# A norm moved from VectorE to ScalarE with its statistics worked out for pairs of tiles, and an expert stage that computes its hidden values already turned, from weight slots

## The chip, the cores and the metric

The kernel runs on one core of a Trainium2 chip. The metric is the device time of one execution in microseconds, the median over several runs. A second number, the span of a profiled execution, runs from its first to its last instruction.

## The reference

A gated cross-attention layer over 8192 tokens (128 sequences of 64) of width 128, with 16 heads of 8, and behind it a mixture of 8 experts of which each token uses 2. All is float32.

```python
x = x + tanh(g_xattn) * attention(layernorm(x), ctx, ctx)     # rotary q and k, softmax over 64 keys
x = x + tanh(g_ffn)   * experts(layernorm(x))

# experts, for each token:
logits = xt @ gate_w.T + gate_b
top_v, top_i = top_k(logits, 2)
act = h0 * silu(h1)          # h0 = xt @ w0[e].T + b0[e], h1 = xt @ w1[e].T + b1[e], 256 wide
out_e = act @ w2[e].T + b2[e]
out = sum(softmax(top_v) * out_e of the two chosen)

def layernorm(x): return (x - mean(x)) / sqrt(var(x) + 1e-5)
```

## The kernel before

A tile is 128 tokens by 128 columns; there are 64. The program is written out engine by engine; semaphores order the engines, and nothing but the order of the code sets the order of the work on an engine.

**First loop: attention and routing.** It is a software pipeline. In step s each stage works on tile s minus its lag: NORM1 -1 (statistics of the first norm), XN 0 (normalized tile), TURN 1, VALUE 3, SCORE 6, PROB 7, BACK 8, WO 9 (the second residual, and the statistics of the second norm), XN2 10, GATE 11, TOP 12, ROUTE 15 and PLACE 16 (every fourth step, for four tiles), SCATTER 17. `steps` writes out the first 18 steps and the drain, with a loop of 8 steps between. In a step:

- SyncE loads x and ctx of a tile four tiles ahead and places the rotated keys (8 copies every second step); parts of the expert weights go in between, into SBUF.
- VectorE: rotary products (L974, L988, L1028), statistics (L983, L1012 for the first norm, L1069, L1077 for the second), the peaks of the scores (L995) and their subtraction (L1002), the top 8 (L999, L1007), the second norm's write (L1021), residual, logits, reciprocal and attention output, and every fourth step the routing.
- ScalarE: copies of transposed probabilities (L717, twice), of turned tiles (L721), of values (L727) and of the mix (L732), the first norm's write (L739), and the exponentials (L746, twice).
- TensorE: scores (L522), transposes of the exponentials (L536), the four turns (L548 to L556), values (L569), mix (L580), projections (L596), and the transposes and products of BACK, WO and GATE (L615 to L621), every fourth step rank products (L627 to L632). Score products of a tile wait until the scores of the tile before are subtracted.
- GpSimd: rotary additions (L856, L862), two indirect scatters of 128 rows (L821), every fourth step the shares (L870 to L877), the bias on x (L882), and `norms`: negated mean, variance plus eps, its power -0.5 (L841), and the shift of the first norm (L845). One call a step does the first norm of tile s+1 and the second of tile s-9, in two columns.

The statistics stand in rings of four tiles, `routed` in one of eight; a slot of `routed` is free once its scatters have landed.

**Between the loops** VectorE makes the list of blocks from the counts. A block is 128 rows of one expert; there are 136 places in the list. It writes each block's row and, per lap of 8 blocks, one word with eight base-8 digits, the experts.

**Second loop: the experts.** SyncE loads the rows of a block (L464) up to eight blocks ahead. Step k works, by lags, on rows transpose (0), hidden (1), activation (2), its transposes (3) and result (4). TensorE: L648 turns the rows, L656 the activation (two transposes), L665 the hidden values (one product with 512 columns), L681 the result (two products). Float32 products run in two passes, transposes in one. ScalarE copies both transposes (L758, L763), does silu (L771) and scales the result (L775). VectorE: L1148 and L1149 copy the row's target and weight, L1156 multiplies by silu, L1161 adds the hidden bias while it moves 512 columns out of PSUM, L1175 adds the result's bias. GpSimd scatters the result (L896). Weights and biases of all experts lie in SBUF; TensorE and VectorE find the expert's by digits of the lap's word, which they read from SBUF (`lap_word`), three words in 16 blocks.

**Last,** pairs of results are loaded, added to x and stored.

Of the kernel before, what the change touches and what calls it, by code (L numbers as in the profile page):

```python
# [16 lines left out]
F32 = mybir.dt.float32  # L17
# [26 lines left out]
NORM1, XN, TURN, VALUE, SCORE, PROB, BACK, WO, XN2, GATE, TOP, SCATTER = -1, 0, 1, 3, 6, 7, 8, 9, 10, 11, 12, 17  # L44
ROUTE, PLACE = 15, 16
# [5 lines left out]
ROWS_T, META, HIDDEN, GLU, ACT_T, RESULT = 0, 1, 1, 2, 3, 4  # L51
BLOCK_DRAIN = 4
# [33 lines left out]
def block_steps(engine, lap):  # L86


    def pair(ii, count):
        words = lap(ii, 8, ahead=True)  # L90
        lap(ii + 1, count, words)

    pair(0, 8)
    with engine.Fori(1, BLOCKS // 16) as jj:
        pair(2 * jj, 8)
    pair(BLOCKS // 8 - 1, BLOCK_DRAIN)

# [9 lines left out]

assert BLOCKS // 8 % 2 == 1


def flamingo_block(nc, a, out):
    with ExitStack() as ctx:
# [7 lines left out]
        rows_dram = nc.dram_tensor("rows_by_expert", [E * REGION + P, ROW], F32, kind="Internal").ap()  # L120
        result_dram = nc.dram_tensor("results_by_slot", [2 * TOKENS, D], F32, kind="Internal").ap()
# [23 lines left out]
        minus_half = sb("minus_half", [P, 2])  # L145
        minus_one = sb("minus_one", [P, 4])
        one = sb("one", [P, 4])
        eps = sb("eps", [P, 2])
# [6 lines left out]
        w01 = sb("w01", [P, E * 2 * H])  # L155
        b01 = sb("b01", [P, E * 2 * H])
        w2 = sb("w2_sb", [P, E * 2 * D])
        b2 = sb("b2_sb", [P, E * D])
# [4 lines left out]
        stats = sb("stats", [P, 4, 2, 6])  # L163
        mv = sb("mv", [P, 4, 2, 2])
        var_eps = sb("var_eps", [P, 4, 2])
        rstd = sb("rstd", [P, 4, 2])
        neg_mean = sb("neg_mean", [P, 4])
        shift1 = sb("shift1", [P, 4])
# [52 lines left out]
        place_value = sb("place_value", [P, 8])  # L221
        digits = sb("digits", [P, BLOCKS])
        lap_experts = sb("lap_experts", [P, BLOCKS // 8])
        lap_experts_i = sb("lap_experts_i", [P, BLOCKS // 8 + 1], I32)
        blk_row_i = sb("blk_row_i", [P, BLOCKS], I32)

# [3 lines left out]
        hid = sb("hid", [P, 2, 2 * H])  # L230
        silu = sb("silu", [P, 2, H])
        act_sb = sb("act_sb", [P, 2, H])
# [36 lines left out]
        x_in = [sem(f"x_in{i}") for i in range(4)]  # L269
# [32 lines left out]
        shift_done = sem("first_norm_shift_ready")  # L302
# [27 lines left out]
        h_done = sem("hidden_done")  # L330
        hb_done = sem("hidden_biased")
        silu_done = sem("silu_done")
        act_done = sem("act_done")
        at_done = sem("act_turned")
        at_ready = sem("act_t_ready")
# [11 lines left out]
        W_LOADS = 2  # L347
# [23 lines left out]
        def listed(engine, table, first, count, most):  # L371

            return list(nc.values_load_multi_w_load_instructions(
                table[0:1, bass.ds(first, count)], engines=(engine,), min_val=0, max_val=most)[1])

        def lap_word(engine, ii):

            return listed(engine, lap_experts_i, ii + 1, 1, E ** 8 - 1)[0]

        def last_and_this_lap(engine, ii):  # L380
            if isinstance(ii, int) and ii == 0:
                return None, lap_word(engine, ii)
            return listed(engine, lap_experts_i, ii, 2, E ** 8 - 1)

        def experts_near(words):

            before_lap, now = words

            def expert(i):
                word = now if i >= 0 else before_lap  # L390
                return word // E ** (i % 8) % E
            return expert


        @program.sync
        def _(sp):
# [34 lines left out]
            for k in range(LAP):  # L431
                load(0, k)
                place_keys(0, k)
# [813 lines left out]
```

## Time and profile before

| | us |
|---|---|
| median of 3 runs | 712.4 |
| lowest, highest | 711.5, 713.7 |
| the profiled execution's time | 713.8 |
| its span | 712.0 |

| engine | busy us | share of the span |
|---|---|---|
| TensorE (PE) | 579.2 | 81% |
| VectorE (DVE) | 581.7 | 82% |
| ScalarE (ACT) | 424.9 | 60% |
| GpSimd (POOL) | 479.8 | 67% |

The page of the profile cuts the span in 40 slices of 17.8 us. VectorE stands at 9 tenths through the first loop, TensorE in both loops. Between them is a valley of some 50 us in which GpSimd alone is well filled, and behind the second loop the DMA engines are at 9 tenths. The granted TensorE clock is 9 or more of 10 in both loops.

In the rows of the trace, start and duration come first, then engine, line of the code, operation, what it writes and reads, and in brackets how long the engine had been idle and what ended that. Operations of one engine overlap: the next starts a little before the end of the last. "PEld" is the load of a stationary operand.

### The profile page before, as it was taken

Reading aid. Unit: us, or ns where it says so; the run is one execution under the profiler, and the core shown is the slowest. Engines: PE = TensorE matmul, PEld = TensorE weight load, DVE = VectorE, ACT = ScalarE, POOL = GpSimd, SP = SyncE. Lnnn points to the kernel's source line nnn. Section 1 sums busy time; section 2 is a strip of 40 time slices with the busy share of each in tenths; the row PEclk is TensorE's granted clock in tenths of the full one; section 3 lists DMA queues with packets and bytes.
Section 4 is the critical chain, followed back from the end, with each engine's and each line's share of the span. In section 5 each row is a group of like instructions: output and inputs, shape, how many; then the busy total and the mean of one; then the engine's idle time right before and its main releaser. Section 6 shows DMA issues by size and latency. Waiting matters only on the chain.

```text
span 712.0 us, 22960 instructions
## 1 busy us (share of the span) xinstructions
PE 579.2 (81%) x5834; PEld 409.6 (58%) x5835; DVE 581.7 (82%) x1936; ACT 424.9 (60%) x1149; POOL 479.8 (67%) x767
## 2 busy tenths in 40 slices
PE   1889999989899898999986109999999999999400
PEld 0557776667666676666654005666666666676300
DVE  6569999999999999999996707887888887888442
ACT  1567777767677677777764006666666666666300
POOL 5644588888888888888888743555555555546465
PEclk9999999999999999999998559999999999999755
DMA  2221223223222232231110212222222222222299
GB/s 70 84 85 46 76 64 84 73 59 102 61 78 76 61 91 67 70 87 57 42 41 31 68 45 72 76 79 71 74 77 70 75 78 73 78 67 68 70 336 316
DMA packets 71905, 58.75 MB, mean 83 GB/s; under 512 B 13980, under 2 KB 63519, under 8 KB 71856
## 3 DMA queue, kind: packets, MB, share of 16 engines
q1 hardware_dynamic: 63152, 41.16, 20.9%
q0 software_dynamic: 8448, 16.93, 6.9%
q8 instruction: 23, 0.38, 0.2%
q14 instruction: 26, 0.21, 0.1%
q10 hardware_dynamic: 256, 0.07, 0.1%
HBM read 32.21 MB, written 22.23 MB: 76 GB/s over the span
## 4 chain that ended last, share of the span: by engine, by line
PE 36%; POOL 22%; issue 19%; DVE 11%; DMA 6%; SPq 2%; ACT 1%; POOLq 1%; ACTq 1%; DVEq 1%
PE ps L665 16%; POOL rows_by_expert L821 9%; PE ps L681 8%; POOL rstd L841 4%; PE ps L656 4%; DMA k_bd<-results_by_slot 3%; POOL x_sb L882 2%; PE ps L648 2%; DVE peak L995 2%; DMA rows_by_expert<-routed,place_i 2%; POOL share L872 1%; SPq L428 1%; DVE routed L1021 1%; DVE hid L1161 1%; PE ps L596 1%
## 5 line engine op out<-in xcount | busy, mean ns | idle before, releaser
L896 POOL DMA_INDIRECT results_by_slot<-yw,home_i x136 | 133.2, 980 | 117.0 <-issue 67.8
L821 POOL DMA_INDIRECT rows_by_expert<-routed,place_i x128 | 130.1, 1017 | 33.6 <-issue 31.2
L665 PE MATMUL ps<-w,rows_t 128*128 x272 | 144.8, 614 | 0.0
L681 PEld LDWEIGHTS ps<-w_sb,act_t 128*128 128x128 f32 x544 | 81.8, 191 | 64.1 <-issue 61.5
L771 ACT ACTIVATE silu<-hid 128x256 f32<-128x256 f32 x136 | 56.7, 417 | 82.2 <-DVE hid L1161 77.9
L1161 DVE TENSOR_TENSOR hid<-ps,b 128x512 f32<-128x512 f32 x136 | 93.9, 690 | 7.3 <-PE ps L665 2.4
L717 ACT COPY probs_t<-ps 128x512 f32<-128x512 f32 x128 | 68.9, 589 | 38.1 <-PE ps L536 31.3
L522 PE MATMUL ps<-k_bd,q_rot 64*64 64x512 f32 x512 | 69.7, 612 | 24.3 <-DVE probs L1002 20.2
L536 PEld LDWEIGHTS ps<-ident,probs 128*128 128x128 f32 x512 | 54.9, 141 | 53.0 <-issue 33.7
L681 PE MATMUL ps<-w_sb,act_t 128*128 x544 | 82.9, 275 | 0.0
L746 ACT ACTIVATE probs<-probs 128x512 f32<-128x512 f32 x128 | 73.2, 619 | 12.0 <-DVE probs L1002 9.8
L1002 DVE TENSOR_TENSOR probs<-ps,peak 128x1024 f32<-128x1024 f32 x64 | 78.4, 1224 | 0.2
L995 DVE TENSOR_REDUCE peak<-ps 128x16 f32<-128x1024 f32 x64 | 77.4, 1210 | 0.0
L596 PE MATMUL ps<-turned,kq_by_dim 128*128 128x256 f32 x256 | 74.2, 413 | 2.2 <-ACT turned L721 1.8
L1156 DVE TENSOR_TENSOR act_sb<-hid,silu 128x256 f32<-128x256 f32 x136 | 57.9, 426 | 20.3 <-ACT silu L771 16.3
L536 PE MATMUL ps<-ident,probs 128*128 128x128 f32 x512 | 70.6, 281 | 1.0 <-ACT probs L746 0.9
L648 PE MATMUL ps<-ident,rows 128*128 128x128 f32 x136 | 38.2, 281 | 31.7 <-DMA rows<-rows_by_expert 26.1
L841 POOL TENSOR_TENSOR rstd<-var_eps,minus_half 128x2 f32<-128x2 f32 x74 | 53.1, 718 | 5.8
L721 ACT COPY turned<-ps 128x512 f32<-128x512 f32 x74 | 44.5, 601 | 19.4 <-PE ps L556 10.9
L656 PE MATMUL ps<-ident,act_sb 128*128 128x128 f32 x272 | 52.9, 276 | 0.8 <-DVE act_sb L1156 0.8
L775 ACT ACTIVATE yw<-y_sb,weight 128x128 f32<-128x128 f32 x136 | 52.6, 387 | 1.1 <-DVE y_sb L1175 0.9
L974 DVE TENSOR_TENSOR rope_mul<-ps,by_dim 128x512 f32<-128x512 f32 x64 | 44.1, 689 | 11.0 <-PE ps L596 8.9
(139 smaller groups left out, 1229.3 us busy)
## 6 DMA issues: line engine op xcount, KB each, us to landing
rows<-rows_by_expert SPq DMA_DIRECT2D x136, 65.0 KB, 1.8
k_bd<-results_by_slot SPq DMA_DIRECT2D x16, 512.0 KB, 5.0
x_sb<-in_x SPq DMA_DIRECT2D x64, 64.0 KB, 2.4
ctx_in<-in_ctx SPq DMA_DIRECT2D x64, 64.0 KB, 2.3
k_bd<-k_rot SPq DMA_DIRECT2D x256, 16.0 KB
out<-x_sb SPq DMA_DIRECT2D x16, 256.0 KB, 4.4
results_by_slot<-yw,home_i POOLq DMA_INDIRECT x136
w<-in_w SPq DMA_DIRECT2D x8, 256.0 KB
```

Of the source, the lines that this page charges most:

```text
L536: last = nc.tensor.transpose(pt_ps[:, u, j * P:(j + 1) * P], probs[:, r, u, 2 * j:2 * j + 2, :].rearrange("p h k -> p (h k)"), ident[:])
L596: last = nc.tensor.matmul(proj_ps[:, 256 * turn:256 * turn + 256], w[:, turn, :], turned[:, r:r + 2, src, :], start=True, stop=True)
L656: last = nc.tensor.transpose(ps[:, 4 + r, c * P:(c + 1) * P], act_sb[:, r, c * P:(c + 1) * P], ident[:])
L665: nc.tensor.matmul(ps[:, r, :], rows_t[:, r, :], w01[:, bass.ds(hidden_at, 2 * H)], start=True, stop=True).then_inc(h_done, 1)
L681: last = nc.tensor.matmul(ps[:, 6 + r, 0:D], act_t[:, r, c, :], w2[:, bass.ds(result_at + c * D, D)], start=(c == 0), stop=(c == 1))
L746: nc.scalar.activation(v, v, ACT.Exp, scale=SCALE).then_inc(exp_done, 1)
L821: nc.gpsimd.indirect_dma_start(out=rows_dram, out_offset=bass.IndirectOffsetOnAxis(ap=place_i[:, r, slot:slot + 1], axis=0), in_=routed[:, ...
L841: nc.gpsimd.tensor_tensor(rstd[:, r, :], var_eps[:, r, :], minus_half[:], ALU.pow).then_inc(rstd_done, 1)
L896: nc.gpsimd.indirect_dma_start(out=result_dram, out_offset=bass.IndirectOffsetOnAxis(ap=home_i[:, r, :], axis=0), in_=yw[:, r, :], in_offs ...
L995: nc.vector.tensor_reduce(peak[:, r], v, AX.X, ALU.max).then_inc(peak_done, 1)
L1002: nc.vector.tensor_tensor(probs[:, r], v, peak[:, r].unsqueeze(3).to_broadcast([P, 2, 8, S]), ALU.subtract).then_inc(shifted, 1)
L1161: nc.vector.tensor_tensor(hid[:, r, :], ps[:, r, :], b01[:, bass.ds(hidden_at, 2 * H)], ALU.add).then_inc(hb_done, 1)
```

## The change

Two parts, both in one edit.

**The norms.** The second norm's write goes from VectorE to ScalarE, as an activation with the reciprocal deviation as scale and the shift as bias, for both copies of the tile. `norms` on GpSimd runs every second step, for two tiles and both norms at once (four columns), and makes both shifts. For that NORM1's lag becomes -3 and all lags from XN2 on grow by one; SCATTER is 18. Rings of statistics have eight tiles. SyncE loads x up to eight tiles ahead.

**The expert stage.** The two halves of the hidden values are computed with the weights as stationary operand and the turned rows as moving one, in four products of 128 columns. They come out turned, so the activation needs no transpose. Silu reads PSUM, with its bias as a column; VectorE adds the other bias and multiplies in one operation per half. The lags become ROWS_T 0, HIDDEN 1, GLU 2, RESULT 3. All weights and biases of an expert are first gathered in DRAM (`wall_dram`, 900 values a partition); each of eight slots in SBUF (`wall`) gets a copy of them when its expert differs from that of the block eight places before. One word a block in the list holds row, expert and that flag; SyncE alone reads it. Orders in a step: TensorE row transpose, result, hidden; ScalarE row copy, scaling, silu; VectorE target and weight, activation, result's bias.

```diff
-NORM1, XN, TURN, VALUE, SCORE, PROB, BACK, WO, XN2, GATE, TOP, SCATTER = -1, 0, 1, 3, 6, 7, 8, 9, 10, 11, 12, 17
-ROUTE, PLACE = 15, 16
+NORM1, XN, TURN, VALUE, SCORE, PROB, BACK, WO, XN2, GATE, TOP, SCATTER = -3, 0, 1, 3, 6, 7, 8, 9, 11, 12, 13, 18
+ROUTE, PLACE = 16, 17
...
-ROWS_T, META, HIDDEN, GLU, ACT_T, RESULT = 0, 1, 1, 2, 3, 4
-BLOCK_DRAIN = 4
+ROWS_T, META, HIDDEN, GLU, RESULT = 0, 1, 1, 2, 3
+BLOCK_DRAIN = 3
+WALL = 2 * H + 2 * D + D + 4
...
+                code = listed(mybir.EngineType.SP, blk_row_i, 8 * lap, 8, 16 * E * REGION + 15,
...
+                for k in range(8):
+                    if again:
+                        sp.wait_ge(weight_done, 8 * lap + k - 7)
+                    sp.dma_start(rows[:, k, :], rows_dram[bass.ds(code[k] // 16, P), :]).then_inc(r_in[k], 16)
+                    if again:
+                        sp.wait_ge(yb_done, 8 * lap + k - 7)
+                    sp.dma_start(wall[:, k, :], wall_dram[bass.ds(code[k] // 2 % 8 * P, P), :],
+                                 cond=code[k] % 2).then_inc(wall_in[k], 16)
...
-                    nc.tensor.matmul(ps[:, r, :], rows_t[:, r, :], w01[:, bass.ds(hidden_at, 2 * H)],
-                                     start=True, stop=True).then_inc(h_done, 1)
...
+                    pe.wait_ge(rt_ready, j + 1)
+                    pe.wait_ge(wall_in[q], 16 * (ii + (k - HIDDEN) // 8) + 16)
+                    if block_runs(ii, k, HIDDEN + 2):
+                        pe.wait_ge(act_done, j - 1)
+                    for w, done in ((1, h1_done), (0, h0_done)):
+                        for c in range(2):
+                            last = nc.tensor.matmul(ps[:, 2 * r + w, c * P:(c + 1) * P],
+                                                    wall[:, q, w * H + c * P:w * H + (c + 1) * P],
+                                                    rows_t[:, r, :], start=True, stop=True)
+                        last.then_inc(done, 1)
...
+                if runs(ii, k, XN2):
+                    t = tile(ii, k, XN2)
+                    r = (k - 1) % 8
+                    q = (k - XN2) % 8
+                    act.wait_ge(shift_done, LAP // 2 * ii + (k - 1) // 2 + 2)
+                    if runs(ii, k, XN2 + 8):
+                        act.wait_ge(scat[q], 32 * rounds(ii, k, XN2, 8))
+                    nc.scalar.activation(routed[:, q, :, 0:D], x[:, t, :].unsqueeze(1).to_broadcast([P, 2, D]), ACT.Identity,
+                                         bias=shift[:, r, 1:2], scale=rstd[:, r, 1:2]).then_inc(xn2_ready, 1)
...
+                    for c in range(2):
+                        nc.scalar.activation(silu[:, r, c, :], ps[:, 2 * r + 1, c * P:(c + 1) * P], ACT.Silu,
...
-                if runs(ii, k, NORM1) or runs(ii, k, WO):
+                if k % 2 == 0 and (runs(ii, k, -2) or runs(ii, k, WO + 1)):
                     norms(ii, k)
...
-                    nc.vector.tensor_scalar(routed[:, q, :, 0:D], x[:, t, :].unsqueeze(1).to_broadcast([P, 2, D]),
-                                            mv[:, r, 1, 0:1], rstd[:, r, 1:2], ALU.subtract, ALU.mult).then_inc(xn2_ready, 1)
...
+                    for c in range(2):
+                        last = nc.vector.scalar_tensor_tensor(
+                            act_t[:, r, c, :], ps[:, 2 * r, c * P:(c + 1) * P], wall[:, (k - GLU) % 8, WALL - 4 + c:WALL - 3 + c],
+                            silu[:, r, c, :], ALU.add, ALU.mult)
+                    last.then_inc(act_done, 1)
```

How the work stands in a row then. In these rows, the line of the code comes first (of the kernel that is shown: the same code has other line numbers in the changed one), then the operation, what it writes and reads, and its shape; ISA and REGISTER_ALU are waits and reckoning of the engine's own.

ScalarE, a step of the first loop, before:

```order
L721 COPY turned<-ps 128x512
L727 COPY v_bd<-ps 64x16x8 x2
L732 COPY mixed<-ps 128x256
L736 REGISTER_ALU
L738 REGISTER_ALU
L739 ISA
L739 ACTIVATE xn<-x_sb,shift,rstd 128x128
L743 REGISTER_ALU
L746 ACTIVATE probs<-probs 128x512 x2
```

and changed:

```order
L702 COPY turned<-ps 128x512
L708 COPY v_bd<-ps 64x16x8 x2
L713 COPY mixed<-ps 128x256
L717 ISA
L719 REGISTER_ALU
L720 ISA
L720 ACTIVATE xn<-x_sb,shift,rstd 128x128
L728 ISA
L729 ISA
L729 ACTIVATE routed<-x_sb,shift,rstd 128x2x128
L733 REGISTER_ALU
L736 ACTIVATE probs<-probs 128x512 x2
```

The second norm's write stands between the first norm's and the exponentials.

GpSimd, in the first loop from one bias addition to a rotary addition two steps on, before:

```order
L882 TENSOR_TENSOR x_sb<-x_sb,alike 128x128
L830 REGISTER_ALU
L833 TENSOR_TENSOR neg_mean<-mv,minus_one 128x1
L836 REGISTER_ALU
L838 REGISTER_ALU
L839 TENSOR_TENSOR var_eps<-mv,eps 128x2
L841 TENSOR_TENSOR rstd<-var_eps,minus_half 128x2
L845 TENSOR_TENSOR shift<-neg_mean,rstd 128x1
L853 REGISTER_ALU
L855 REGISTER_ALU
L856 TENSOR_TENSOR k_rot<-rope_sum,kb_tab 128x256
```

and changed:

```order
L845 TENSOR_TENSOR k_rot<-rope_sum,kb_tab 128x256
L812 DMA rows_by_expert<-routed,place_i 66688x130 x2
L870 REGISTER_ALU
L871 ISA
L871 TENSOR_TENSOR x_sb<-x_sb,alike 128x128
L848 ISA
L851 TENSOR_TENSOR q_part<-rope_mul,qb_tab 128x256
L812 DMA rows_by_expert<-routed,place_i 66688x130 x2
```

The norms have left the odd steps: behind the bias addition the next step's rotary addition follows. In even steps they have four columns each.

VectorE, a block of the second loop, before:

```order
L1148 CAST home_i<-rows 128x1
L1149 COPY weight<-rows 128x1
L1155 REGISTER_ALU
L1156 TENSOR_TENSOR act_sb<-hid,silu 128x256
L1161 ISA
L1161 TENSOR_TENSOR hid<-ps,b 128x512
L1167 ISA
L1169 ISA
L1174 REGISTER_ALU
L1175 ISA
L1175 TENSOR_TENSOR y_sb<-ps,b_sb 128x128
```

and changed:

```order
L1127 CAST home_i<-rows 128x1
L1128 COPY weight<-rows 128x1
L1133 ISA
L1137 SCALAR_TENSOR_TENSOR act_t<-ps,wall,silu 128x128 x2
L1146 TENSOR_TENSOR y_sb<-ps,wall 128x128
```

ScalarE there, changed:

```order
L752 COPY rows_t<-ps 128x128
L756 ACTIVATE yw<-y_sb,weight 128x128
L765 ACTIVATE silu<-ps,wall 128x128 x2
```

The hidden bias has left VectorE as an operation of its own, and the scaling stands ahead of the silus, where it stood behind the one silu.

## Rows read from the trace of the kernel before

**Rows 1.** Busy us (instructions) by stretch, granted clock, DMA share, GB/s.

```profile
76.00:354.00 278.00, 258.63 (x3589) 190.25 (x3590) 273.02 (x916) 202.07 (x461) 233.63 (x438) 1.00 0.26 73
...
422.00:671.00 249.00, 234.93 (x1224) 159.82 (x1224) 196.27 (x680) 157.51 (x545) 133.11 (x136) 0.98 0.26 71
671.00:712.00 41.00, 0.00 (x0) 0.00 (x0) 12.71 (x16) 0.00 (x0) 20.91 (x17) 0.50 0.89 307
```

**Rows 2.** Timeline of VectorE: peak subtraction, steps 15 and 64.

```profile
79.28 1.22 DVE L1002 TENSOR_TENSOR probs<-ps,peak 128x1024 f32<-128x1024 f32 x1
...
353.87 1.23 DVE L1002 TENSOR_TENSOR probs<-ps,peak 128x1024 f32<-128x1024 f32 x1
```

**Rows 3.** Timeline of GpSimd in the first loop.

```profile
205.66 0.96 POOL L821 DMA_INDIRECT rows_by_expert<-routed,place_i  x1 [0.30 <-issue]
...
207.06 0.19 POOL L833 TENSOR_TENSOR neg_mean<-mv,minus_one 128x1 f32<-128x1 f32 x1
...
207.48 0.72 POOL L841 TENSOR_TENSOR rstd<-var_eps,minus_half 128x2 f32<-128x2 f32 x1
...
208.51 0.73 POOL L862 TENSOR_TENSOR q_part<-rope_mul,qb_tab 128x256 f32<-128x256 f32 x1
...
222.21 1.04 POOL L872 TENSOR_TENSOR share<-odds,minus_one 128x4 f32<-128x4 f32 x1
...
227.83 0.96 POOL L821 DMA_INDIRECT rows_by_expert<-routed,place_i  x1 [0.30 <-issue]
```

**Rows 4.** Timeline of TensorE and ScalarE where TensorE sets the pace.

```profile
66.78 1.09 PE L536 MATMUL ps<-ident,probs 128*128 128x128 f32 x8
...
70.58 1.14 ACT L746 ACTIVATE probs<-probs 128x512 f32<-128x512 f32 x2
...
71.84 1.09 PE L536 MATMUL ps<-ident,probs 128*128 128x128 f32 x8
```

**Rows 5.** Chain of work that ended last: start, us, what.

```profile
481.73 0.97 PE ps L665 x2
...
509.82 0.97 PE ps L665 x2
```

**Rows 6.** Timeline of one block in the second loop, all engines.

```profile
438.95 0.27 PE L648 MATMUL ps<-ident,rows 128*128 128x128 f32 x1
...
439.41 0.28 DVE L1175 TENSOR_TENSOR y_sb<-ps,b_sb 128x128 f32<-128x128 f32 x1
...
439.53 0.42 ACT L771 ACTIVATE silu<-hid 128x256 f32<-128x256 f32 x1 [0.49 <-DVE hid L1161]
439.61 0.14 DVE L1148 CAST home_i<-rows 128x1 int32<-128x1 f32 x1
...
439.71 0.19 PEld L681 LDWEIGHTS ps<-w_sb,act_t 128*128 128x128 f32 x1 [0.24 <-issue]
439.85 0.39 ACT L775 ACTIVATE yw<-y_sb,weight 128x128 f32<-128x128 f32 x1
...
439.98 0.42 DVE L1156 TENSOR_TENSOR act_sb<-hid,silu 128x256 f32<-128x256 f32 x1 [0.17 <-ACT silu L771]
440.14 0.61 PE L681 MATMUL ps<-w_sb,act_t 128*128 x4
...
440.14 0.24 ACT L758 COPY rows_t<-ps 128x128 f32<-128x128 f32 x1
...
440.58 0.27 PE L648 MATMUL ps<-ident,rows 128*128 128x128 f32 x1
```

**Rows 7.** Groups of instructions, 100 to 400 us: busy us, mean ns.

```profile
L1021 DVE TENSOR_SCALAR routed<-x_sb,mv,rstd 128x256 f32 (+1 forms) x55 | 28.7, 521 | 8.6 <-DMA rows_by_expert<-routed,place_i 6.7 <-POOL rstd L841 1.8
...
L739 ACT ACTIVATE xn<-x_sb,shift,rstd 128x128 f32 (+1 forms) x45 | 22.2, 494 | 24.1 <-POOL shift L845 23.8
```

**Rows 8.** Timeline of GpSimd at the end of the second loop.

```profile
670.12 0.98 POOL L896 DMA_INDIRECT results_by_slot<-yw,home_i  x1 [0.30 <-issue]
```

**Rows 9.** DMA issues: KB each, median us to landing.

```profile
k_bd<-results_by_slot SPq DMA_DIRECT2D x16, 512.0 KB, 5.0
```

More of the change, by code:

```diff
@@ L86, in block_steps @@
 def block_steps(engine, lap):
[L89 to L96, printed above, removed]
+    lap(0, 8)
+    with engine.Fori(1, BLOCKS // 8) as ii:
+        lap(ii, 8)
+    lap(BLOCKS // 8, BLOCK_DRAIN)
 def block(ii, k, lag):
@@ L268, in flamingo_block @@
         setup_done = sem("setup_done")
-        x_in = [sem(f"x_in{i}") for i in range(4)]
+        x_in = [sem(f"x_in{i}") for i in range(8)]
         c_in = [sem(f"ctx_in{i}") for i in range(4)]
@@ L369, in all_counted, with listed @@
             return values
-        def listed(engine, table, first, count, most):
+        def listed(engine, table, first, count, most, safe=None):
             return list(nc.values_load_multi_w_load_instructions(
[L374 to L392, printed above, removed]
+                table[0:1, bass.ds(first, count)], engines=(engine,), min_val=0, max_val=most,
+                skip_runtime_bounds_check_because=safe)[1])
         @program.sync
@@ L431, in _ @@
             for k in range(LAP):
-                load(0, k)
+                load_x(0, k)
+                if k < 4:
+                    load_ctx(0, k)
+            for k in range(LAP):
+                if k >= 4:
+                    load_ctx(0, k)
+                load_x(1, k)
                 place_keys(0, k)
-            for part in range(4):
+            for part in range(3):
                 load_expert(0, part)
-            with sp.Fori(1, E) as ii:
+            with sp.Fori(1, E - 1) as ii:
                 for k in range(LAP):
-                    load(ii, k)
+                    load_ctx(ii, k)
+                    load_x(ii + 1, k)
                     place_keys(ii, k)
                     load_expert(ii, k)
+            for k in range(LAP):
+                load_ctx(E - 1, k)
+                place_keys(E - 1, k)
+                load_expert(E - 1, k)
             for k in range(0, 6, 2):
@@ L458, in load_blocks @@
             def load_blocks(lap, again):
-                for quad in (0, 4):
-                    at = listed(mybir.EngineType.SP, blk_row_i, 8 * lap + quad, 4, E * REGION)
-                    for k in range(quad, quad + 4):
-                        if again:
-                            sp.wait_ge(weight_done, 8 * lap + k - 7)
-                        sp.dma_start(rows[:, k, :], rows_dram[bass.ds(at[k - quad], P), :]).then_inc(r_in[k], 16)
+                code = listed(mybir.EngineType.SP, blk_row_i, 8 * lap, 8, 16 * E * REGION + 15,
+                              "the list is made from counts of rows on the chip, 128 to a block, clamped to the last expert")
+                for k in range(8):
[6 more added lines that the diff above has]
+                                 cond=code[k] % 2).then_inc(wall_in[k], 16)
             load_blocks(0, False)
@@ L636, in _, with block_step @@
             steps(pe, step)
[L639 to L642 removed]
+            def block_step(ii, k):
                 if block_runs(ii, k, ROWS_T):
@@ L709, in _ @@
             act.wait_ge(setup_done, 1)
+            act.wait_ge(b_turned, 1)
+            nc.scalar.copy(b01_cols[:], ps[:, 0, 0:4 * E]).then_inc(b_cols_done, 1)
             def step(ii, k):
@@ L899, in block_step, with lap @@
                         oob_is_err=False).then_inc(y_out[r], 16)
-            def lap(ii, count, words=None, ahead=False):
+            def lap(ii, count):
                 for k in range(count):
```

290 lines of the change are left out of this document (122 added, 168 removed).

## The prediction, made before the changed kernel was run

> **What bounds the kernel now.** I read the busy times by stretch first [rows 1]. The attention and routing loop (76 to 354 us), its drain (to 422) and the expert loop (to 671) carry the change; the 41 us behind, which add the results, are not touched.
>
> In the first loop VectorE is busy 273.0 of 278 us and TensorE 258.6, so I asked what one step costs. VectorE's subtraction of the peak, once a step, starts at 79.28 and 49 steps later at 353.87: 274.59 / 49 = 5.604 us [rows 2]. GpSimd is as full: between second scatters four steps apart, with one routing group among them, are 227.83 - 205.66 = 22.17 us, 5.54 a step, and it waits there for no other engine [rows 3]. TensorE, where nothing holds it, needs 5.06 us from one set of score transposes to the next (66.78 to 71.84) [rows 4]; rank products come on top every fourth step, and its busy time is 258.6 / 49.6 steps = 5.21, ends counted double. I take 5.15. So GpSimd (5.54) and VectorE stand together in front, and the step is 0.06 above the fuller one.
>
> In the expert loop the hidden product of one place in the list comes back 16 blocks later after 28.09 us (481.73 to 509.82), 1.756 a block [rows 5]. Within it a block takes 1.63 us on TensorE, from row transpose to row transpose (438.95 to 440.58) [rows 6]: four passes of the result take 0.44 (440.14 to 440.58), 0.11 each; the row transpose and the two of the activation are three passes like them, 0.33; 0.86 is left for the hidden product. The other 28.09 - 16 x 1.63 = 2.0 us are the reads of a list word. ScalarE and VectorE form a second ring there, a little shorter.
>
> **Part 1, the norms.** VectorE loses the write of the normalized rows, 0.52 us on average [rows 7]: 5.60 - 0.52 = 5.08 a step. The second wait ahead of each aggregation costs no engine time as long as GpSimd, whose reads it protects, keeps up: the ring is eight deep instead of four.
>
> GpSimd: the norms of a tile take 207.06 to 208.51, 1.45 us, of which the power of two columns is 0.72; the power of four columns, in the routing, is 1.04 [rows 3]. A pair therefore costs 1.45 + 0.32 = 1.77, 0.89 a tile: 5.54 - 0.56 = 4.98 us. The other three operations have four columns instead of one or two and are taken as unchanged.
>
> ScalarE gains an activation of 256 columns with a scale and a bias column. The same form with 128 columns is 0.494 [rows 7]; 128 columns more cost at most silu 256 less copy 128, 0.42 - 0.24 = 0.18 [rows 6]. I take 0.10: 0.6 us, 0.5 from start to start. It stands ahead of the exponentials, for which TensorE's next transposes wait. Where TensorE sets the pace, the two exponentials start at 70.58 and take 1.14, so the first ends about 71.2; the transposes start at 71.84 [rows 4]: 0.6 us of cover for 0.5. If GpSimd is late, or a scatter has not landed (ScalarE now waits for the ring slot, with the exponentials and the next copies queued behind), that cover is gone and each 0.1 us shows.
>
> TensorE is then late next, at 5.15, and with the 0.06 of before the step is about 5.20: 49 x (5.20 - 5.604) = -19.8 us. Bounds: 5.10 (-24.7) and 5.45, where ScalarE's chain takes back over half (-7.5). The path behind the norm is one step deeper, and GpSimd, with all scatters to issue, sets the pace of the drain: two scatters more there, at 0.96 + 0.30 us [rows 3], +2.5. The two new steps in front hold statistics alone, and x arrives a lap earlier: 0 for both (+1 to -3). **Part 1: -17 us.**
>
> **Part 2, the expert stage.** TensorE drops the two activation transposes and the word reads; its hidden product becomes eight passes of 128 columns with weights of their own, the form of the four in 0.44: 13 x 0.11 = 1.43 us a block. The load of the weights lies beside the passes there.
>
> But another ring now decides. VectorE does the activation of block k-1 and then the bias of result k-2; ScalarE scales result k-2 and then does the silu of k. So silu(k-1), activation(k-1), y(k-2), yw(k-2), silu(k) is one full turn for each block. Its length [rows 6]: two activations and y are three operations of 128 columns with a PSUM input. y takes 0.28 and its follower starts 0.20 behind it (439.41, 439.61), so 0.20 + 0.20 + 0.28 = 0.68. The way to the other engine is 0.03 (silu ends 439.95, activation 439.98), twice 0.06. Scaling to next start 0.29 (439.85 to 440.14). Each silu has 128 columns from PSUM and a bias column: the plain copy of that size from PSUM is 0.24, the scaling of 128 from SBUF, with a scale column, 0.39. I take 0.35, nearer to the one with a column operand, and 0.26 to the start of the second, since followers start about 0.09 before an end. 0.68 + 0.06 + 0.29 + 0.26 + 0.35 = 1.64, say 1.65 us. Bounds: silus like the copy 1.44, silus like the 128-column norm of [rows 7] (0.40 + 0.494) 1.92.
>
> These rows show that a column operand costs ScalarE time. The Trainium skill (ScalarE: Activation LUTs, What ACT_TABLE_LOAD costs) puts it at about 93 ns a pointer operand on 186 ns and 0.833 ns a column; a silu would be 0.386, the ring 1.71, the time 689 us. The 128-column rows agree with it (0.39 for one operand, 0.494 for two); the input from PSUM is why I stay below.
>
> 136 x (1.65 - 1.756) = -14.4 us. GpSimd can follow: its last scatter starts 0.30 behind the end of one of 0.98, 1.28 a block [rows 8]. SyncE issues two copies a block, five steps ahead.
>
> The weights now come by slot and expert, at most 8 x 8 = 64 copies of 128 x 900 x 4 B = 461 KB. The last stretch moves 307 GB/s [rows 1], so a copy fills the DMA engines for 1.5 us; a block's other traffic takes 0.26 x 1.756 = 0.46. In the eight blocks from a change of expert on, 1.96 us of transfers meet blocks of 1.65: 2.5 us of lag. The lead is 5 x 1.65 = 8.3 us, less about 5.0 to land, as for the 512 KB chunks [rows 9]. It is just hidden; without that cover 2.5 us would show at each of seven changes, +17. Ahead of the first block the copy shows, +1.5; the end is one block step shorter, -1. **Part 2: -14 us.** The copies to DRAM and the bias columns lie under the first loop, where DMA is at 0.26; VectorE's list lies under the last scatters as before.
>
> **Sum.** -17 - 14 = -31. The profiled execution spans 712.0 us and took 713.8; it becomes 681 and 683. The median of the runs is 712.4, 1.4 below, so I predict 681.
>
> **Rivals.**
> A. The ring comes out at its lower bound and TensorE (1.43) sets the pace, 1.47 a block: 136 x -0.286 = -39; 712.4 - 17 - 39 = 656. For it: the PSUM copy of 0.24. Against it: the bias column. 12%.
> B. Slower: the same ring at its upper bound, 1.92: +22 against -17, 718 us. It takes back all of part 1 from 1.756 + 17/136 = 1.88 us a block on. For it: the only row with a bias column is the one of 0.494. Against it: that row has a scale column too and reads SBUF. 8%.
> C. ScalarE's chain (its copies, the new activation, the exponentials, TensorE's transposes) or GpSimd's pair of norms, which comes in every second step, binds the first loop at 5.45: -5 instead of -17, 693. For it: 0.1 us of slack. Against it: before, the chain had the wait for the first norm in it, which now comes two tiles earlier. 11%.
> D. The condition doesn't save the transfer: 136 copies at 1.96 us a block set the pace, +28 - 17, 723 (2%). Or the lag at expert changes shows, +17 - 31, 698 (3%).
> E. The short passes are paced by loads that lie behind one another, 0.19 us each as the single one ahead of the four passes (439.71) [rows 6] and not 0.11: 13 x 0.19 = 2.47 a block, +97 - 17, 792. Against it: four passes with four loads in 0.44. 2%. The Trainium skill (TensorE: Matmul & The Clock Gate, Back-to-back issue gap) has 81 ns for a product of 128 columns and 131 for one of 512, so that four short ones cost 2.5 times the long one; with 0.11 and 0.43 a pass here, this trace doesn't agree.
>
> **How the numbers follow.** The forecast (both parts work, 665 to 700) has 62%, A 12, B 8, C 11, D 5, E 2. The range of 657 to 704 takes in the forecast, C, the lag of D and the near part of A; what is left out is about 20%. Faster by over 0.3%, about 2 us and the least that can be told from no change: 62 + 12 + 11 + 3, and 1 of B: 0.89. Within 0.3%: 0.02. Slower: the rest of B, the first half of D, and E: 0.09.
>
> **What would show it.** In the profile after: peak subtractions 5.2 us apart; no 128x256 write on VectorE, one of 0.6 on ScalarE; a power of four columns at 1.04, half as often; score products that wait less for the shifted scores. In the expert loop a block each 1.65 us with no pause every 16, TensorE with 0.2 us of gap a block, silus of 0.35 that start when the scaling ahead of them is through. Weight copies in bursts of eight with TensorE not waiting for them. It is wrong if TensorE waits for weights, if a silu is over 0.45, or if the score products' place is taken by waits for exponentials or copies.

## The result, and the profile after

| | before | after |
|---|---|---|
| median, us | 713.3 | 708.5 |
| lowest, highest | 711.5, 713.8 | 708.0, 710.4 |
| span of the profiled execution | 712.0 | 708.5 |

The ratio is 0.9942, 95% interval 0.9922 to 0.9962. The kernel became 5 us faster where 31 were forecast; 708.5 lies above the range. The stages say where it went. The busy times by stretch, columns as in [rows 1], the stretches moved to the stages of this kernel:

```profile
76.00:341.00 265.00, 258.84 (x3608) 191.10 (x3607) 256.24 (x870) 222.83 (x515) 211.41 (x341) 1.00 0.24 68
410.00:668.00 258.00, 235.53 (x1768) 203.23 (x1768) 126.55 (x680) 147.61 (x545) 133.60 (x136) 0.98 0.57 182
668.00:708.50 40.50, 0.00 (x0) 0.00 (x0) 12.80 (x16) 0.00 (x0) 20.79 (x16) 0.50 0.92 311
```

In the first loop TensorE is now the fullest engine (258.8 of 265 us). VectorE is relieved by 0.40 us a step (256.24 us over 50.2 steps, after 273.02 over 49.6) and stands right behind it, and GpSimd is relieved too. In the expert stage VectorE has 126.6 us of work where it had 196.3, and the stage is longer all the same. TensorE's first row transposes (timeline), and SyncE's first load of results in this kernel and, below it, in the kernel before:

```profile
413.47 0.48 PE L644 MATMUL ps<-ident,rows 128*128 128x128 f32 x1 [25.54 <-DMA rows<-rows_by_expert]
415.67 0.48 PE L644 MATMUL ps<-ident,rows 128*128 128x128 f32 x1 [1.73 <-DMA rows<-rows_by_expert]
```

```profile
668.18 1.76 SPq L476 DMA_DIRECT2D k_bd<-results_by_slot  x4
```

```profile
672.33 1.77 SPq L479 DMA_DIRECT2D k_bd<-results_by_slot  x4
```

Before, the first transpose stood at 425.94. So the way up to the experts is 12.5 us shorter (17 forecast), the expert stage is 254.7 us instead of 246.4, 8.3 longer (14 less forecast), and the rest 0.6 longer: -3.5 in all.

**First loop.** Peak subtractions of steps 15 and 64 [rows 2]; the power on four columns and on the routing's four [rows 3]; and the two norm writes of ScalarE as groups of 100 to 400 us [rows 7]:

```profile
79.64 1.22 DVE L989 TENSOR_TENSOR probs<-ps,peak 128x1024 f32<-128x1024 f32 x1
...
338.19 1.22 DVE L989 TENSOR_TENSOR probs<-ps,peak 128x1024 f32<-128x1024 f32 x1
```

```profile
206.87 1.04 POOL L832 TENSOR_TENSOR rstd<-var_eps,minus_half 128x4 f32<-128x4 f32 x1
...
221.19 1.04 POOL L861 TENSOR_TENSOR share<-odds,minus_one 128x4 f32<-128x4 f32 x1
```

```profile
L729 ACT ACTIVATE routed<-x_sb,shift,rstd 128x256 f32 (+1 forms) x56 | 33.2, 593 | 10.0 <-DMA rows_by_expert<-routed,place_i 6.1 <-POOL shift L835 3.8
...
L720 ACT ACTIVATE xn<-x_sb,shift,rstd 128x128 f32 (+1 forms) x45 | 22.3, 496 | 0.0
```

The step is 258.55 / 49 = 5.277 us. TensorE's waits of 100 to 330 us, in the kernel before and, below it, in this one (us in total, times, longest):

```profile
PE ps L522 <- DVE probs L1002: 15.9, 25, 1.0
```

```profile
PE ps L521 <- DVE probs L989: 2.5, 7, 0.5
PE ps L535 <- ACT probs L736: 2.2, 6, 0.5
```

The wait for VectorE's subtraction is nearly gone. As much again is now a wait for ScalarE's exponentials, which was not there before; together it is 4.7 us in 43.6 steps, 0.11 a step. The drain, from step 64 to the first row transpose, is 75.3 us where it was 72.1.

**Expert stage.** A stretch of it, the timelines of ScalarE, VectorE and TensorE (the last line is cut off by the end of the stretch; before, see [rows 6]):

```profile
611.50 0.61 ACT L765 ACTIVATE silu<-ps,wall 128x128 f32<-128x128 f32 x2
...
612.98 0.40 ACT L756 ACTIVATE yw<-y_sb,weight 128x128 f32<-128x128 f32 x1 [0.71 <-DVE y_sb L1146]
613.28 0.61 ACT L765 ACTIVATE silu<-ps,wall 128x128 f32<-128x128 f32 x2
```

```profile
612.14 0.61 DVE L1137 SCALAR_TENSOR_TENSOR act_t<-ps,wall,silu 128x128 f32<-128x128 f32 x2 [0.86 <-ACT silu L765]
612.66 0.28 DVE L1146 TENSOR_TENSOR y_sb<-ps,wall 128x128 f32<-128x128 f32 x1
```

```profile
611.56 1.06 PE L667 MATMUL ps<-rows_t,wall 128*128 128x128 f32 x8
612.45 0.27 PE L644 MATMUL ps<-ident,rows 128*128 128x128 f32 x1
612.80 0.71 PE L653 MATMUL ps<-wall,act_t 128*128 128x128 f32 x4
613.35 0.50 PE L667 MATMUL ps<-rows_t,wall 128*128 128x128 f32 x3
```

One turn, silu to silu, is 613.28 - 611.50 = 1.78 us; over 112 row transposes the mean is 1.801, with 0.09 more once a lap. Read it as the prediction's ring, the chain of operations that each have to wait for the one before and that leads back to its own start: silus 0.61, way 0.03, activations 0.52 (612.14 to 612.66), y 0.28, way 0.04, scaling 0.30. ScalarE waits 0.71 for y, VectorE 0.86 for the silu, and TensorE fits its 13 passes in between. All terms are as forecast but one: the activations take 0.52 where 0.20 + 0.20 was put. The groups of the page:

```profile
L1137 DVE SCALAR_TENSOR_TENSOR act_t<-ps,wall,silu 128x128 f32<-128x128 f32 x272 | 82.9, 346 | 120.5 <-ACT silu L765 113.8
...
L756 ACT ACTIVATE yw<-y_sb,weight 128x128 f32<-128x128 f32 x136 | 54.6, 402 | 99.6 <-DVE y_sb L1146 72.3
...
L765 ACT ACTIVATE silu<-ps,wall 128x128 f32<-128x128 f32 x272 | 82.6, 353 | 0.6 <-PE ps L667 0.6
```

### The profile page after: what moved, and what is told of

The parts are those of the page before. It is cut to its first block and busy times, and to the rows that moved or that the text cites. A ratio compares the mean times of both kernels' runs of the same rounds, so it can differ in the third digit from the quotient of the medians.

```text
span 708.5 us, 23356 instructions
## 1 busy us (share of the span) xinstructions
PE 578.0 (82%) x6379; PEld 451.6 (64%) x6379; DVE 490.3 (69%) x1863; ACT 441.1 (62%) x1215; POOL 449.5 (63%) x643
## 5 line engine op out<-in xcount | busy, mean ns | idle before, releaser
L1137 DVE SCALAR_TENSOR_TENSOR act_t<-ps,wall,silu 128x128 f32<-128x128 f32 x272 | 82.9, 346 | 120.5 <-ACT silu L765 113.8
L812 POOL DMA_INDIRECT rows_by_expert<-routed,place_i x128 | 127.0, 992 | 36.9 <-issue 32.8
L667 PE MATMUL ps<-rows_t,wall 128*128 128x128 f32 x1088 | 145.4, 277 | 0.0
L667 PEld LDWEIGHTS ps<-rows_t,wall 128*128 128x128 f32 x1088 | 134.1, 194 | 0.0
L756 ACT ACTIVATE yw<-y_sb,weight 128x128 f32<-128x128 f32 x136 | 54.6, 402 | 99.6 <-DVE y_sb L1146 72.3
L653 PE MATMUL ps<-wall,act_t 128*128 128x128 f32 x544 | 96.6, 300 | 13.0 <-DVE act_t L1137 6.3
L653 PEld LDWEIGHTS ps<-wall,act_t 128*128 128x128 f32 x544 | 71.4, 191 | 44.2 <-DVE act_t L1137 31.6
L765 ACT ACTIVATE silu<-ps,wall 128x128 f32<-128x128 f32 x272 | 82.6, 353 | 0.6 <-PE ps L667 0.6
L752 ACT COPY rows_t<-ps 128x128 f32<-128x128 f32 x136 | 35.7, 263 | 29.7 <-PE ps L644 29.7
L595 PEld LDWEIGHTS ps<-turned,kq_by_dim 128*128 128x128 f32 x256 | 44.3, 193 | 12.3 <-issue 1.9
```

The source lines that it names most:

```text
L595: last = nc.tensor.matmul(proj_ps[:, 256 * turn:256 * turn + 256], w[:, turn, :], turned[:, r:r + 2, src, :], start=True, stop=True)
L653: last = nc.tensor.matmul(ps[:, 6 + r, 0:D], act_t[:, r, c, :], wall[:, q, 2 * H + c * D:2 * H + (c + 1) * D], start=(c == 0), stop=(c == 1))
L667: last = nc.tensor.matmul(ps[:, 2 * r + w, c * P:(c + 1) * P], wall[:, q, w * H + c * P:w * H + (c + 1) * P], rows_t[:, r, :], start=True, ...
L765: nc.scalar.activation(silu[:, r, c, :], ps[:, 2 * r + 1, c * P:(c + 1) * P], ACT.Silu, bias=wall[:, (k - HIDDEN) % 8, WALL - 2 + c:WALL - ...
L812: nc.gpsimd.indirect_dma_start(out=rows_dram, out_offset=bass.IndirectOffsetOnAxis(ap=place_i[:, r, slot:slot + 1], axis=0), in_=routed[:, ...
L1137: last = nc.vector.scalar_tensor_tensor(act_t[:, r, c, :], ps[:, 2 * r, c * P:(c + 1) * P], wall[:, (k - GLU) % 8, WALL - 4 + c:WALL - 3 + c],
```

## The experiments

My theory after this reading: the expert stage is paced by the ring silu, activation, y, scaling, silu, too long by VectorE's activations. Rivals: the transfers (weights, rows, scatters) pace it, or TensorE's own sequence. A mean block below is the time from one row transpose of TensorE to the next, taken from the 17th to the 129th and divided by 112. The runs are told in the order of the argument.

**1 and 2. Each part alone.** The kernel before with the edits of the norms only (`norms`, L729, the rings of eight, the x loads), and with those of the expert stage only.

> The norm part alone, on the expert stage of before. The split of the two traces by stage gives the norm part -12.4 us up to the first row transpose and the expert part +8.3 up to the first load of results. If the parts add, this kernel takes 713.3 - 12.4 = 700.9 us (699 to 703), with the step of the first loop at 5.28 us and the block of the expert stage at 1.756. Rival: the two parts disturb each other (the eight further copies of weights into device memory, the wider setup, the changed list), so that the norm part alone is worth the 17 us that were forecast, and the kernel comes to 696 us with a step near 5.20.

Measured 699.9 us, ratio 0.9831 (0.9815 to 0.9848), step 5.26, first row transpose at 413.05: the norm part is worth 12.5 us, as the stages of the whole say, so nothing of it depends on the other.

> The expert part alone, on the norms of before. If the parts add: 713.3 + 8.9 = 722 us (720 to 724), the step of the first loop 5.60 us, the block 1.80. Rival (the parts disturb each other): 713 us or less, with a block nearer to the 1.65 us that were forecast.

Measured 736.7 us, ratio 1.0349 (1.0332 to 1.0367). The mean block is the same 1.80, but the step of the first loop is (367.17 - 78.71) / 49 = 5.887 instead of 5.604. Neither case foresaw that. VectorE's timeline there, the page's instruction queue q14, and the same queue between 145 and 330 us alone (packets, MB, share):

```profile
139.72 0.69 DVE L936 TENSOR_TENSOR rope_mul<-ps,by_dim 128x512 f32<-128x512 f32 x1 [3.06 <-issue]
142.03 1.23 DVE L957 TENSOR_REDUCE peak<-ps 128x16 f32<-128x1024 f32 x1 [1.43 <-issue]
```

```profile
q14 instruction: 41, 0.34, 0.2%
```

```profile
q14 instruction: 16, 0.13, 0.3%
```

The same pair of waits without a releaser comes again at 188.5 and 238.0: once in each pass of the loop, at its first operation.

**5. The expert part alone, eight memsets put back.**

```diff
+            for i in range(8):
+                nc.vector.memset(filler[:, i:i + 1], 0.0).then_inc(filled, 1)
```

> The expert part alone took 736.7 us where the parts' sum gave 722. In its trace the step of the first loop is 5.887 us (5.604 before), and VectorE stands 3.0 us at the first operation of each pass of the loop and 1.4 us at the peak search behind it with no releaser in the trace (0.4 us before), while the instruction queue q14 moved 41 pieces of 16 KB (26 before, 21 in the changed kernel). The expert part takes eight memsets out of VectorE's setup, ahead of that loop. This kernel puts eight memsets of a scratch tile back there, and changes nothing else. Theory (where VectorE's loop lies in the pieces of its program decides how often it is fetched): q14 back to about 26 pieces, the step at 5.60, the kernel 713.3 + 8.9 = 722 us (720 to 724). Rival (the copies of weights into device memory delay the loop's data or instructions): unchanged, 736 us, step 5.89.

Measured 722.6 us, ratio 1.0131 (1.0112 to 1.0150), step 5.619. The queue, and VectorE at the head of a pass:

```profile
q14 instruction: 22, 0.17, 0.1%
```

```profile
137.24 0.69 DVE L940 TENSOR_TENSOR rope_mul<-ps,by_dim 128x512 f32<-128x512 f32 x1 [0.44 <-issue]
```

Eight instructions that do nothing made the kernel 14 us faster. Between 145 and 330 us, where the queue moved 16 pieces above, it moves none here. So the place of VectorE's loop in its program cost 14 us, and the expert part itself +9.5, near the 8.9 that the stages gave. The Trainium skill (Runtime: NRT & Kernel Launch, Instruction fetch mechanics) has the cause that fits: instructions come in blocks of 16 KiB, two are held, and a taken branch to one that isn't held waits for its fetch. That the pieces inside the loop and the waits come and go together agrees with it. The pieces are of 8 KB by the line of the page (0.34 MB in 41), not of 16 as the expectation above says. Which address decided stays open.

**3. The silu ahead of the scaling.** In ScalarE's `block_step`, nothing else:

```diff
-                if block_runs(ii, k, RESULT):
-                    ... nc.scalar.activation(yw[:, (k - RESULT) % 8, :], y[:, (k - RESULT) % 2, :], ACT.Copy, ...
                 if block_runs(ii, k, HIDDEN):
                     ... nc.scalar.activation(silu[:, r, c, :], ps[:, 2 * r + 1, c * P:(c + 1) * P], ACT.Silu, ...
+                if block_runs(ii, k, RESULT):
+                    ... nc.scalar.activation(yw[:, (k - RESULT) % 8, :], y[:, (k - RESULT) % 2, :], ACT.Copy, ...
```

> In the changed kernel's expert stage ScalarE does the silu of block k-1 ahead of the scaling of block k-3, nothing else is moved. Theory (ring): each block waits once round silu, activation, y, scaling, silu, 1.80 us. With the two exchanged the way back to the silu spans two blocks, so the ring asks only 0.9 us of a block, and the next limit is TensorE's own 13 passes, 13 x 0.11 = 1.43 us plus gaps: 1.43 to 1.60 a block, 136 x (1.80 - 1.50) = -41 us, the kernel 658 to 682 us, about 668. Rival 1 (the copies of weights and the transfers of rows pace the stage): the block stays at 1.80 and the kernel at 708. Rival 2 (TensorE's own sequence, its latencies between results and hidden products included, takes 1.7 or more): 695 us or above.

Measured 669.4 us, ratio 0.9397 (0.9381 to 0.9412). TensorE's timeline, its share of 450 to 600 us (columns as in [rows 1]), and what it waits for from 430 to 620 (us in total, times, longest):

```profile
560.80 0.27 PE L644 MATMUL ps<-ident,rows 128*128 128x128 f32 x1
560.91 0.61 PE L653 MATMUL ps<-wall,act_t 128*128 128x128 f32 x4
561.36 1.06 PE L667 MATMUL ps<-rows_t,wall 128*128 128x128 f32 x8
562.25 0.27 PE L644 MATMUL ps<-ident,rows 128*128 128x128 f32 x1
```

```profile
450.00:600.00 150.00, 149.07 (x1320) 147.44 (x1319) 95.76 (x502) 108.28 (x406) 98.14 (x101) 1.00 0.63 202
```

```profile
PE ps L644 <- DMA rows<-rows_by_expert: 1.8, 3, 0.9
PE ps L653 <- DVE act_t L1137: 0.8, 1, 0.8
```

A block is 1.45 us, 13 passes and 0.02, in the mean 1.491. ScalarE now starts a block's silus without waiting for the y of two blocks before, so that one turn of the ring spans two blocks. Two blocks of code exchanged on one engine are worth 39 us. Both rivals are out. No version that does the whole computation was faster, and it beats both kernels; runs 9 and 10 end 1 to 2 us lower, but leave work out.

**6. The other way to cut the ring.** `y` and `yw` with lag 4 instead of 3, and on VectorE `y` ahead of the activation.

> The changed kernel with VectorE's y and ScalarE's scaling one block later (block k-4 at step k) and y ahead of the activation on VectorE. This is another way to cut the same ring: y of block k-4 no longer stands behind the activation of block k-2. Theory (ring): a block falls to TensorE's own pace, 1.45 us as in the run with the silu ahead of the scaling (one in 1.49 in the mean), so the kernel takes 669 us (666 to 673). Rival (the exchange on ScalarE helped for another reason, for example because PSUM or the buffer of y came free sooner): the block stays over 1.6 us and the kernel over 690 us.

Measured 670.8 us, ratio 0.9401 (0.9385 to 0.9416), block 1.45, mean 1.501. The ring it is.

**4. The size of the term.** VectorE's activations leave out the first bias, and with it the column operand and its addition.

```diff
-  nc.vector.scalar_tensor_tensor(act_t[:, r, c, :], ps[...], wall[:, q, WALL - 4 + c:...], silu[:, r, c, :], ALU.add, ALU.mult)
+  nc.vector.tensor_tensor(act_t[:, r, c, :], ps[...], silu[:, r, c, :], ALU.mult)
```

> The two activations of VectorE multiply the hidden product by the silu without adding the first bias (the bias b0 is left out of the computation), so that a scalar_tensor_tensor with a column of 128 x 1 becomes a plain tensor_tensor of the same 128 columns. Theory (ring, the mis-sized term): one of them took 0.346 us in the trace where y, a tensor_tensor of equal size, takes 0.28, and the second starts 0.26 behind the first where 0.20 was forecast; two spacings shrink by 0.06 each, so a block takes 1.80 - 0.12 = 1.68 us and the kernel 708.5 - 136 x 0.12 = 692 us (690 to 695). Rival (the form of the instruction costs nothing, the column of 0.26 is PSUM's or the block is paced elsewhere): 708 us, unchanged.

Measured 694.0 us, ratio 0.9738 (0.9722 to 0.9754), block 1.678. The group, and VectorE's timeline:

```profile
L1137 DVE TENSOR_TENSOR act_t<-ps,silu 128x128 f32<-128x128 f32 x272 | 66.4, 286 | 118.6 <-ACT silu L765 112.4
```

```profile
609.83 0.49 DVE L1137 TENSOR_TENSOR act_t<-ps,silu 128x128 f32<-128x128 f32 x2 [0.86 <-ACT silu L765]
610.23 0.28 DVE L1145 TENSOR_TENSOR y_sb<-ps,wall 128x128 f32<-128x128 f32 x1
```

y now starts 0.40 behind the first activation, the 0.20 + 0.20 of the prediction, where it was 0.52; the group's mean is 286 ns instead of 346. The form with the column operand costs VectorE 0.06 us an instruction, 0.12 a block, and the block shrinks by just that. Whether the column or the addition that goes with it is what costs, this run doesn't part.

**9. The same edit where the ring is cut.**

> The kernel with the silu ahead of the scaling (669.4 us), and the first bias b0 left out of the computation as in the run before, which was worth 14.5 us in the ring. Theory (the ring has gone, TensorE's 13 passes bound a block at 1.45 us): the shorter activation buys nothing, 669 us (667 to 670), block 1.45 to 1.49. Rival (the instruction's form costs on VectorE wherever it stands, and VectorE is still on the path): 655 us.

Measured 668.3 us, ratio 0.9386 (0.9372 to 0.9401), mean block 1.489: 1 us for what was worth 14.5 in the ring.

**7. Every block copies its weights.** `blk_new` compares `blk_em` with itself for equality, so that the condition of the copy is always true from the second lap on.

> The changed kernel with the condition always true from the second lap on: each of the 136 blocks copies its 450 KB of weights, not 64. Theory (in the changed kernel the copies lie beside the ring and cost nothing while a slice of the span moves up to 335 GB/s): 450 + 65 + 64 KB a block at 270 to 300 GB/s (the slices of the trace in which copies run) take 2.0 to 2.2 us, more than the ring's 1.80, so the block becomes 2.1 us and the kernel 708.5 + 128 x 0.3 = 747 us (735 to 765), with TensorE waiting for the DMA of weights. Rival (copies are never the bound at 1.8 us a block): 708 us, and then the condition buys nothing here.

Measured 709.2 us, ratio 0.9937 (0.9919 to 0.9955): the rival was right. The stretch 450 to 650 us of this run and of the changed kernel:

```profile
450.00:650.00 200.00, 190.49 (x1448) 164.28 (x1447) 103.06 (x555) 118.95 (x447) 109.20 (x112) 1.00 0.99 333
```

```profile
450.00:650.00 200.00, 190.27 (x1447) 164.07 (x1446) 103.00 (x556) 119.00 (x446) 109.03 (x111) 1.00 0.56 176
```

The DMA engines go from 0.56 to 0.99 and no block is longer (mean 1.797). My 270 to 300 GB/s were rates of slices in which copies ran only part of the time, no ceiling. At 1.80 us a block the condition buys nothing.

**11. The same, ring cut.**

> The kernel with the silu ahead of the scaling, and the weights copied for every block. In the changed kernel the copies of every block cost nothing at 1.80 us a block, at up to 355 GB/s in a slice. Theory (the transfers have a ceiling of their own near 330 to 350 GB/s, which the slower block hid): 579 KB a block x 1.024 / 340 GB/s = 1.74 us, so the block grows from 1.49 to 1.74 and the kernel to 669.4 + 128 x 0.25 = 701 us (690 to 712): here the condition pays. Rival (transfers never bind): 669 us.

Measured 685.2 us, ratio 0.9626 (0.9611 to 0.9641), mean block 1.625.

```profile
450.00:620.00 170.00, 164.03 (x1358) 154.59 (x1359) 102.06 (x522) 114.20 (x419) 102.89 (x105) 1.00 1.02 364
```

Here the transfers bind, and the condition is worth 16 us. The ceiling is 364 GB/s, above the 340 I took: 592 thousand bytes (579 KB x 1.024) at 364 are 1.63 us, the block measured. The Trainium skill (DMA: Bandwidth & Descriptors, Specifications) puts the limit of HBM for a core at about 358 GB/s; the 364 of this trace, which hold reads and writes, lie 2% above it. That it is this limit that binds here is not shown.

**10. Two of 13 passes left out.**

> The kernel with the silu ahead of the scaling, and the second of the two result products left out of the computation: two of TensorE's 13 fp32 passes a block go. Theory (TensorE is the bound, each pass 0.11 us): the block falls from 1.45 to 1.23 us, unless ScalarE's copy, two silus and scaling (0.26 + 0.61 + 0.40 = 1.27 us at most) or GpSimd's scatter (0.98 + 0.30 = 1.28 us) stand next, so 1.23 to 1.28, and the kernel 669.4 - 136 x 0.19 = 643 us (638 to 650). Rival (the 1.45 us are a chain over engines, not TensorE's own work): above 655 us.

Measured 667.0 us, ratio 0.9360 (0.9338 to 0.9383). The block is 1.23 us where no weights are copied, as expected, but up to 3.0 us, for as many as five blocks in a row, while a burst of copies runs, and 1.471 in the mean. TensorE's waits of 430 to 620 us, and one of them:

```profile
PE ps L644 <- DMA rows<-rows_by_expert: 19.3, 30, 1.5
```

```profile
559.92 0.33 PE L644 MATMUL ps<-ident,rows 128*128 128x128 f32 x1 [1.50 <-DMA rows<-rows_by_expert]
562.02 0.33 PE L644 MATMUL ps<-ident,rows 128*128 128x128 f32 x1 [0.65 <-DMA rows<-rows_by_expert]
```

So this expectation was missed, and by the kernel's time alone its rival (above 655) would stand; the steady block of 1.23 says otherwise. TensorE's passes are the bound of a steady block, and the bursts of eight copies, with rows queued behind them, stand right next to it. My expectation summed steady blocks and forgot the bursts.

**12. Rows ahead of weights in the first lap.**

> The kernel with the silu ahead of the scaling, and in the first lap each block's weights are issued behind the rows of the next block. In the trace of the changed kernel the second block's rows landed 2.2 us behind the first's, queued behind the first 450 KB of weights, and the first hidden product waited for the second transpose. Theory (rows behind weights hold the start): 0.5 to 1.5 us less, 668.3 us (667.8 to 669.0). Rival (the first hidden product waits for its 450 KB anyway): no change or up to 0.5 us more.

Measured 669.4 us, ratio 0.9400 (0.9387 to 0.9413), against 669.4: nothing. The second transpose comes 0.69 us behind the first instead of 2.45, the third 3.85 behind that. The first hidden product waits for its weights anyway:

```profile
414.85 2.05 PE L672 MATMUL ps<-rows_t,wall 128*128 128x128 f32 x8 [1.54 <-DMA wall<-weights_by_expert]
```

**8. The second norm back on VectorE, pairs kept.** L729 becomes a `tensor_scalar` of VectorE.

> The changed kernel with the second norm's scaling back on VectorE, as a tensor_scalar by the paired columns; the norms worked out in pairs of tiles stay. Theory (VectorE was the bound of the first loop before, and the gain of the norm part is the 0.43 us that left it): VectorE gets its 0.43 us back, of which the pairs give nothing back, step 5.28 + 0.33 = 5.60 us, the kernel 708.5 + 62 x 0.33 = 728 us (722 to 732). Rival (the gain came from the pairs, which take 0.5 us a step off GpSimd): the step stays near 5.30 and the kernel at 710 us.

Measured 725.1 us, ratio 1.0164 (1.0147 to 1.0181), inside the range, but by another sum: the step is (348.64 - 79.39) / 49 = 5.495, and the drain is 79.6 us instead of 75.3. TensorE waits again for VectorE (100 to 330 us):

```profile
PE ps L521 <- DVE probs L980: 10.7, 25, 0.9
```

Of the step's 0.33 us the move to ScalarE brings 0.22. The other 0.11 lie in the very write that was moved back: over 100 to 400 us it takes 405 ns in the mean, where [rows 7] has 521.

```profile
L1002 DVE TENSOR_SCALAR routed<-x_sb,rstd,shift 128x256 f32 (+1 forms) x56 | 22.7, 405 | 14.1 <-DMA rows_by_expert<-routed,place_i 9.5 <-POOL shift L826 4.6
```

In the kernel before, two of these writes, the first of them started with GpSimd's rotary addition at 208.51 [rows 3]:

```profile
208.53 0.86 DVE L1021 TENSOR_SCALAR routed<-x_sb,mv,rstd 128x256 f32 x1
...
219.79 0.38 DVE L1021 TENSOR_SCALAR routed<-x_sb,mv,rstd 128x256 f32 x1
```

Of the 64 writes of that kernel 21 have a rotary addition of GpSimd beside them and take 0.71 us in the mean, the other 43 take 0.40; in this run only one of 64 falls together with one. So the norm's write cost VectorE 0.52 and not 0.40 where GpSimd's additions fell together with it, and with the norms in pairs (or the other lags, which were not parted from them) they no longer do. That the one makes the other long is read from the traces; no run moves such an addition alone. With the longer drain these 0.11 are eaten up: without the expert part's 9.5 this kernel would by that sum be at 715.6, no faster than before.

## Why the prediction was wrong, step by step

It forecast -31 us; the spans say -3.5. The 27 us between them, from the largest:

- **The ring's two activations (20.5 us with what goes with them).** The step that failed is "two activations and y are three operations of 128 columns with a PSUM input ... 0.20 + 0.20 + 0.28 = 0.68". y is a tensor_tensor; the activation also adds a bias column, and takes 0.26 from start to start, so the sum is 0.26 + 0.26 + 0.28 = 0.80. The prediction gave such a column a price on ScalarE, in the silu, and none on VectorE. Run 4 takes the column and its addition away and gives 0.12 us a block back. The mean block is 1.801 where 1.65 was forecast, 0.15 more: 0.12 of the activations, and the rest of scaling and ways (0.37 for 0.35) and the pause once a lap. Over 136 blocks that is 20.5 us. It lies between the forecast and rival B, whose bound of 1.92 was put on the silus; they were right at 0.353.
- **The step, 5.277 for 5.20 (3.8 us).** TensorE is busy 258.84 of 265 us, 5.15 a step, as taken. The term that was too small is the 0.06 of waiting on top, carried over from before: it is 0.12. The waits of the trace account for it, half for VectorE's subtraction and half for ScalarE's exponentials, which now have the norm's write ahead of them; which of the two would have to go first, no run shows. VectorE's relief, GpSimd's power of four at 1.04 and ScalarE's 0.593 for the write were as forecast. The Trainium skill's rule that the prediction named for a column operand (ScalarE: Activation LUTs, What ACT_TABLE_LOAD costs) gives 186 + 213 + 2 x 93 = 585 ns for that write, and the trace agrees; for the silu from PSUM its 386 ns are 33 too many.
- **Ends (3 us).** The drain is +3.2 for +2.5; start and end of the expert stage +2.1 for +0.5, the last stretch +0.6 for 0. The second rows lie behind the first weights (413.47, 415.67), but run 12 shows that the weights themselves are what is waited for.

What held is that a ring over ScalarE and VectorE takes TensorE's place, its way through the engines, and that TensorE's floor is 1.43. Runs 3, 6 and 9 show it at 1.45. Behind the first block no weights are waited for, which held too, with far more room than my working gave: "1.96 us of transfers meet blocks of 1.65" rested on 307 GB/s, and the engines carried 333 at 1.80 us a block without loss. Rival D, 136 copies that set the pace, is out at this block time (run 7); with the ring cut such copies do set it, at 1.63 us a block (run 11). Rivals A, C and E did not occur. Of the three signs named as fatal two did not come, and the third came in part: the score products' wait gave place to one for exponentials, but of 0.05 us a step. The large miss sat in a term that no sign watched, as VectorE's own operations were not on the list.

The larger miss is one of reading. The prediction named the ring, priced it above TensorE's floor by 0.2 us a block, and took it as given. Its order is written in the code, and one exchange removes it.

## What to carry to other kernels

When two engines hand work back and forth, write down the ring in full and ask how many blocks it spans; an operation that belongs to an older block and stands ahead of the newest one's in an engine's order makes it span one instead of two. Here that order was worth 39 us, three times what the norm part brings. Give an operation that reads and adds an extra column its own price on every engine, read the price of an operation together with what runs beside it on other engines, and take a transfer ceiling only from a stretch in which the DMA engines are full.

## What was not expected of the hardware

- VectorE: 128 columns from PSUM take 286 ns as tensor_tensor and 346 ns as scalar_tensor_tensor with a bias column; starts lie 0.20 and 0.26 us apart.
- Eight idle instructions ahead of a loop of VectorE changed a kernel from 736.7 to 722.6 us, with 41 against 22 pieces of 8 KB in an instruction queue. A comparison of two kernels can hold such a jump; the head of a loop with 3 us of "issue" gives it away.
- VectorE's write of 256 columns took 0.71 us in the mean where a rotary addition of GpSimd ran at the same time, up to 0.86, and 0.40 where none did.
- DMA engines at 0.99 with 333 GB/s beside a loop that has slack cost nothing; at 1.02 and 364 GB/s they set its pace.
